# Attention block on eight cores: one program text for batches 1 to 15, and another prologue

### What is the reference?

```python
h = jnp.maximum(_layernorm(x, axis=-1), 0.0)          # x: 128 x 128 x 1024
# _L0_gnn_ref(h, wq, wv=adj, bv, wt=adj, bt, gamma, beta, mean, var); returns x + relu(t):
x_q = jnp.einsum('dc,bcn->bnd', wq, x)                # wq: 32 x 128
x_k = jnp.einsum('dc,bcn->bdn', wq, x)
energy = jnp.einsum('bnd,bdm->bnm', x_q, x_k)         # 1024 x 1024 a batch
attn = jax.nn.softmax(energy, axis=-1)
attn = attn / (EPS + attn.sum(axis=1, keepdims=True))
x_v = jnp.einsum('dc,bcn->bdn', wv, x) + bv[None, :, None]
x_r = jnp.einsum('bdn,bnm->bdm', x_v, attn)
t = jnp.einsum('dc,bcn->bdn', wt, x - x_r) + bt[None, :, None]
# then batch norm of t with mean, var, gamma, beta
# the output is  x + (h + relu(t))
```

### Which lines change?

The text for batch 1 goes and the loop runs from batch 1, with the pieces that would belong to batch -1 left out. With it go the early halves of batch 0's attend. u of batch 0 uses one PSUM bank instead of two. In the prologue the first weights are 168 columns instead of 384 (wq once instead of four times; the identity is made on GpSimd), the other weights are 128 columns and are sent before batch 1's x; the statistics of batches 1 and 2 stand at other places; work on the last weights and on g's low part moves from VectorE to GpSimd; TensorE's 16 warm-up matmuls are dealt out in three groups (8, 3, 5). Layer norm takes three GpSimd instructions instead of four. SPLIT is 4 and PARTS is 1, so the loop's tiles stay as they are.

```diff
-    WARM_UPS = 16
+    WARM_UPS = (8, 3, 5)
...
             sp.wait_ge(x_first, 16)
+            sp.dma_start(more_sb[:, :], more_weights).then_inc(more_in, 16)
             for b in range(1, SLOTS):
                 sp.dma_start(x_sb[:, b, :], x[b]).then_inc(x_in[b], 16)
-                if b == 1:
-                    sp.dma_start(more_sb[:, :], more_weights).then_inc(more_in, 16)
...
+            def warm_up(count):
+                for _ in range(count):
+                    pe.matmul(bank_a[:, :], idle_work[:, 0:P], idle_work[:, :], start=True, stop=True)
             pe.wait_ge(idle_ready, 1)
-            for _ in range(WARM_UPS):
-                pe.matmul(bank_a[:, :], idle_work[:, 0:P], idle_work[:, :], start=True, stop=True)
+            warm_up(WARM_UPS[0])
+            pe.wait_ge(setup_pool, CONSTANTS_DONE)
             pe.wait_ge(setup_dve, ABSMAX_DONE)
-            pe.matmul(max_rows, absmax[:, :], ident, start=True, stop=True).then_inc(max_turned, 1)
-            pe.wait_ge(setup_pool, CONSTANTS_DONE)
+            pe.matmul(max_rows, absmax[:, :], ident[:, :], start=True, stop=True).then_inc(max_turned, 1)
+            warm_up(WARM_UPS[1])
             pe.wait_ge(setup_dve, SPREAD_DONE)
             pe.matmul(max_all, ones[:, :], spread[:, :], start=True, stop=True).then_inc(max_spread, 1)
+            warm_up(WARM_UPS[2])
             pe.wait_ge(setup_dve, WQ_DONE)
             project_q(0, 0)
             project_q(0, 1)
-            pe.wait_ge(more_in, 16)
             pe.wait_ge(setup_dve, WT_DONE)
             pe.matmul(zpsum[0][:, 0:P], wv_sb, wt_f32[:, :], start=True, stop=True).then_inc(setup_pe, 1)
-            pe.matmul(zpsum[1][:, 0:P], bv_sb, wt_f32[:, :], start=True, stop=True).then_inc(setup_pe, 1)
-            for k in range(T):
-                if k == 2:
-                    pe.wait_ge(setup_act, LIMITS)
+            pe.matmul(zpsum[1][:, 0:P], bv_p.to_broadcast([P, P]), wt_f32[:, :], start=True,
+                      stop=True).then_inc(setup_pe, 1)
+            energies(0, 0)
+            energies(0, 1)
+            pe.wait_ge(setup_act, LIMITS)
+            pe.wait_ge(split_done, 2)
+            pe.matmul(bank_a[:, 0:P], all_32[:, :], g_abs[:, :], start=True, stop=False)
+            pe.matmul(bank_a[:, 0:P], ident[:, :], c_abs[:, :], start=False, stop=True).then_inc(limit_ready, 1)
+            energies(0, 2)
+            project_u(0, 0)
+            energies(0, 3)
+            project_u(0, 1)
+            energies(0, 4)
+            project_q(1, 0)
+            project_q(1, 1)
+            for k in range(5, T):
                 energies(0, k)
-                if k == 1:
-                    pe.wait_ge(setup_act, LIMITS)
-                    pe.wait_ge(split_done, 2)
-                    pe.matmul(bank_a[:, 0:P], all_32[:, :], g_abs[:, :], start=True, stop=False)
-                    pe.matmul(bank_a[:, 0:P], ident, c_abs[:, :], start=False, stop=True).then_inc(limit_ready, 1)
-                if k in (3, 4):
-                    if k == 4:
-                        pe.wait_ge(limit_step, 1)
-                    project_u(0, k - 3)
-                elif k == 6:
-                    project_q(1, 0)
-            attend(0, 0, range(HB))
-            project_q(1, 1)
-            attend(0, 2, range(HB))
-            attend(0, 0, range(HB, T))
-            attend(0, 1)
-            for k in range(T):
-                if k == 1:
-                    attend(0, 2, range(HB, T))
-                elif k == 2:
-                    attend(0, 3)
-                energies(1, k)
-                if k == 3:
-                    attend(0, 4)
-                elif k == 4:
-                    project_q(2, 0)
-                elif k == 5:
-                    attend(0, 5)
-                    project_q(2, 1)
-                elif k == 6:
-                    project_u(1, 0)
-                elif k == 7:
-                    attend(0, 6)
-                    project_u(1, 1)
-                    transform(0, 0)
-            for c in range(2, B):
+            for c in range(1, B):
                 energies(c, 0)
-                attend(c - 2, T - 1)
+                if has(c - 2):
+                    attend(c - 2, T - 1)
...
             dve.wait_ge(x_first, 16)
             stats(0, 0)
+            dve.wait_ge(x_in[0], 16)
+            stats(0, 1)
             dve.wait_ge(max_turned, 1)
-            done = step(dve.tensor_reduce(allmax[:, :], max_rows, AX.X, ALU.max))
-            dve.wait_ge(setup_dve, done)
+            max_done = step(dve.tensor_reduce(allmax[:, :], max_rows, AX.X, ALU.max))
+            aggregate(0)
...
-            dve.wait_ge(x_in[1], 16)
-            for g in range(2):
-                stats(1, g)
-            beta_done = step(dve.tensor_scalar(beta[:, :], wq_pow2, wq_pow2, 2.0 ** -18 * C * C, ALU.mult, ALU.mult))
-            aggregate(1)
...
             high_hidden(0)
-            dve.wait_ge(setup_dve, beta_done)
-            step(dve.tensor_scalar(nbeta[:, :], beta[:, :], -1.0, None, ALU.mult))
+            done = step(dve.tensor_scalar(mu[:, :], ipow2[:, 0:1], 2.0 ** 4 / C, None, ALU.mult))
+            assert done == MU_DONE
             low_hidden(0)
             high_hidden(1)
+            step(dve.tensor_scalar(neg_mu[:, :], ipow2[:, 0:1], -2.0 ** 4 / C, None, ALU.mult))
+            low_hidden(1)
+            scale_done = step(dve.tensor_scalar(nbeta[:, :], wq_pow2, wq_pow2, -2.0 ** -18 * C * C, ALU.mult, ALU.mult))
             dve.wait_ge(more_in, 16)
-            done = step(dve.tensor_scalar(wt_f32[:, :], wt_sb, ipow2[:, 0:1], 2.0 ** 9, ALU.mult, ALU.mult))
+            done = step(dve.tensor_scalar(wt_f32[:, :], wt_sb[:, :], ipow2[:, 0:1], 2.0 ** 9, ALU.mult, ALU.mult))
             assert done == WT_DONE
-            low_hidden(1)
             split_q(0, 0)
             split_q(0, 1, sta=False)
             split_q(0, 1, mov=False)
-            def low_g():
-                dve.wait_ge(setup_act, G_HIGH)
-                done = step(dve.tensor_tensor(g_lo[:, :], g_f32[:, :], g_hi[:, :], ALU.subtract))
-                assert done == G_DONE
-            for k in range(T):
-                row_max(0, k, {1: low_g, 2: limit_u, 5: lambda: invert_rowsum(0, 0)}.get(k))
-                if k == 4:
-                    add_c(0, 0)
+            both_stats(1)
+            aggregate(1)
+            dve.wait_ge(setup_dve, scale_done)
+            row_max(0, 0)
+            row_max(0, 1)
+            limit_u()
+            row_max(0, 2)
+            add_c(0, 0)
+            row_max(0, 3)
             add_c(0, 1)
-            split_q(1, 0, sta=False)
-            invert_rowsum(0, 1)
-            split_q(1, 0, mov=False)
+            row_max(0, 4)
+            both_stats(2)
+            aggregate(2)
+            invert_rowsum(0, 0)
+            row_max(0, 5)
+            split_q(1, 0)
+            row_max(0, 6)
             split_q(1, 1)
-            hi_done = step(dve.tensor_copy(wt_hi[:, :], wt_f32[:, :]))
-            dve.wait_ge(setup_pool, BN_DONE)
-            step(dve.tensor_scalar(t_scale[:, :], bn_scale[:, :], wt_pow2, 2.0 ** -9, ALU.mult, ALU.mult))
-            dve.wait_ge(setup_dve, hi_done)
-            done = step(dve.tensor_tensor(wt_lo[:, :], wt_f32[:, :], wt_hi[:, :], ALU.subtract))
-            assert done == DVE_DONE, done
-            dve.wait_ge(x_in[2], 16)
-            for g in range(2):
-                stats(2, g)
-            aggregate(2)
-            for k in range(T):
-                if k in (2, 4, 7):
-                    invert_colsum(0, (0, 2, 4)[(2, 4, 7).index(k)])
-                row_max(1, k)
-                if k == 2:
-                    low_prob(1, 0)
-                elif k == 5:
-                    split_q(2, 0)
-                    invert_rowsum(1, 0)
-                elif k == 6:
-                    split_q(2, 1)
-                    add_c(1, 0)
-                elif k == 7:
-                    dve.wait_ge(x_in[3], 16)
-                    for g in range(2):
-                        stats(3, g)
-                    aggregate(3)
-                    add_c(1, 1)
-            for c in range(2, B):
+            row_max(0, 7)
+            for c in range(1, B):
                 invert_rowsum(c - 1, 1)
-                low_ut(c - 1)
+                if has(c - 2):
+                    low_ut(c - 1, 0)
...
             high_q(0, 1)
-            hidden_f32(1)
-            hidden_high(1)
             act.wait_ge(setup_pe, 2)
...
             act.activation(g_abs[:, :], zpsum[0][:, 0:P], ACT.Abs, scale=mu[:, :]).then_inc(setup_act, 1)
             act.activation(c_abs[:, :], zpsum[1][:, 0:P], ACT.Abs, scale=mu[:, :]).then_inc(setup_act, 1)
-            for k in range(T):
+            softmax(0, 0)
+            hidden_f32(1)
+            hidden_high(1)
+            for k in range(1, T):
                 softmax(0, k)
-                if k in (4, 7):
-                    high_q(1, k // 7)
-            for k in range(T):
```

(138 more changed lines are left out.)

95 lines of the change are left out of this document (41 added, 54 removed).

### Where does the old version spend its time?

The page is one execution under the profiler, slowest core; times in us unless marked ns, Lnnn a source line. Parts: engine busy times, 40 slices in busy tenths (PEclk is TensorE's granted clock), DMA queues, the critical chain, the costliest instruction groups (busy, mean ns, idle before and its releaser), DMA issues.

```text
span 380.4 us, 8954 instructions; the slowest of 8 cores (377.1 to 380.4 us)
## 1 busy us (share of the span) xinstructions
PE 359.4 (94%) x3519; PEld 296.8 (78%) x3519; DVE 327.1 (86%) x696; ACT 310.4 (82%) x548; POOL 281.4 (74%) x251
## 2 busy tenths in 40 slices
PE   6578789999999999999999999999999999999995
PEld 2247657788888888887888888887888888888894
DVE  3798779999999999999999999999999998997711
ACT  1584877989898999999998999989998999969623
POOL 1653098999799797979788797979788797764911
PEclk9688899999999999999999999999999999999999
DMA  4321001020210303030200303030100101010111
GB/s 125 130 65 48 0 6 52 2 81 33 68 45 3 112 2 111 2 112 3 78 35 2 113 2 110 3 112 2 56 2 5 54 1 57 3 58 2 55 57 57
DMA packets 5370, 17.68 MB, mean 46 GB/s; under 512 B 592, under 2 KB 1104, under 8 KB 5328
## 3 DMA queue, kind: packets, MB, share of 16 engines
q1 hardware_dynamic: 5184, 16.91, 12.5%
q10 hardware_dynamic: 144, 0.20, 0.2%
HBM read 8.72 MB, written 8.39 MB: 45 GB/s over the span
## 4 chain that ended last, share of the span: by engine, by line
PE 84%; POOL 5%; ACT 3%; DVE 3%; DMA 3%; issue 1%; SPq 0%; POOLq 0%
PE zpsums L353 31%; PE energy L321 13%; PE zpsums L349 7%; PE zpsums L351 7%; PE zpsums L350 7%; PE bank_a L411 4%; PE bank_a L403 2%; PE bank_a L405 2%; PE bank_a L404 2%; PE bank_b L394 2%; PE bank_b L393 2%; PE bank_b L395 2%; DMA more_sb<-in_more 2%; POOL prob_pair L1023 2%; DVE energy L563 2%; DMA x_sb<-in_x 1%
## 5 line engine op out<-in xcount | busy, mean ns | idle before, releaser
L563 DVE TENSOR_SCALAR_CACHE_REDUCE energy<-energy,nbeta 128x1024 f32<-128x1024 f32 x126 | 161.9, 1287 | 12.8 <-PE energy L321 12.6
L353 PE MATMUL zpsums<-ut,prob 128*128 128x129 f32 x1016 | 141.8, 282 | 0.3 <-POOL ut L1013 0.3
L353 PEld LDWEIGHTS zpsums<-ut,prob 128*128 128x128 f32 x1016 | 124.7, 193 | 0.6 <-POOL ut L1013 0.4
L1023 POOL TENSOR_TENSOR prob_pair<-wide,prob_pair 128x1024 bf16<-128x1024 f32 x45 | 95.4, 2134 | 0.0
L351 PE MATMUL zpsums<-ut_hi,prob_pair 128*128 128x129 f16 x476 | 87.8, 220 | 0.0
L349 PE MATMUL zpsums<-ut_hi,prob_pair 128*128 128x129 f16 x476 | 87.7, 222 | 0.1
L350 PE MATMUL zpsums<-ut_lo,prob_pair 128*128 128x129 bf16 x476 | 87.7, 219 | 0.0
L820 ACT ACTIVATE wide<-energy,nbias_up 128x1024 f32<-128x1024 f32 x60 | 66.6, 1110 | 19.6 <-DVE nbias_up L568 19.6
L820 ACT ACTIVATE prob<-energy,nbias 128x1024 f32<-128x1024 f32 x63 | 70.4, 1117 | 11.2 <-DVE energy L563 11.2
L321 PE MATMUL energy<-q_mov,q_sta 128*128 128x512 f16 x252 | 76.4, 387 | 2.8 <-ACT wide L820 1.5
L1013 POOL TENSOR_TENSOR ut<-u_raw,ut 128x512 f32<-128x512 f32 (+1 forms) x33 | 38.7, 1173 | 32.6 <-DVE ut L594 30.4
(11 more groups left out here) (159 smaller groups left out, 596.4 us busy)
## 6 DMA issues: line engine op xcount, KB each, us to landing
x_sb<-in_x SPq DMA_DIRECT2D x15, 512.0 KB, 3.9
out_y<-xhy SPq DMA_DIRECT2D x15, 512.0 KB, 2.9
x_sb<-in_x SPq DMA_DIRECT2D x2, 256.0 KB, 5.1
out_y<-xhy SPq DMA_DIRECT2D x1, 256.0 KB, 2.6
out_y<-xhy SPq DMA_DIRECT2D x2, 128.0 KB, 1.9
first_sb<-in_first ACTq DMA_DIRECT2D x1, 192.0 KB, 5.1
more_sb<-in_more SPq DMA_DIRECT2D x1, 131.5 KB, 6.2
```

What stands on the lines that cost most here:

```text
L353: mm = pe.matmul(z, prob_f32(b, n)[:, cols], ut[:, b % 2, n, :], start=(n == 0), stop=(n == T - 1))
L563: lowest = dve.tensor_scalar(e_block(b, k)[:, :], e_block(b, k)[:, :], nbeta[:, :], None, ALU.mult, ALU.min, accum_out=nbias[:, k:k + 1])
L1023: pool.tensor_tensor(prob_lo(b, n), wide[:, n, :], prob_hi(b, n), ALU.subtract).then_inc(pool_lo_done, 1)
```

### How long did it take before?

| | |
|---|---|
| median time | 381.25 us (381.12 to 382.48) |
| the profiled execution's own time | 382.25 us |
| span of its slowest core | 380.4 us |
| spans of all cores | 377.1 to 380.4 us |
| mean granted TensorE clock, same core | 0.977 of full speed |
| TensorE busy (matmuls) | 359.4 us, 94% |
| VectorE busy | 327.1 us, 86% |
| ScalarE busy | 310.4 us, 82% |
| GpSimd busy | 281.4 us, 74% |
| chain of work that ended last | TensorE 84%, GpSimd 5%, ScalarE 3%, VectorE 3%, DMA 3% |

### What happened to the run time?

The edit saved 0.7% of the run time.

The kernel after takes 378.83 us (median; 378.75 to 379.07), the kernel before 381.27 us measured beside it: a ratio of 0.993 with a 95% interval of 0.991 to 0.9951, or 2.4 us less. Two executions of this study, of 404 and 405 us, in which the cores of one die had a lower granted clock (0.91 at the lowest), are left out of every time. In the profiled executions the slowest core went from 380.4 to 377.0 us and the mean of the eight cores from 378.3 to 376.4. The profiled execution of the kernel before took 382.25 us, 1 us above the median, and that of the kernel after 378.77, so differences between the two slowest cores come out about 1 us too large; the means of the eight cores are safer.

The account below looks back on a forecast made before the run. TensorE was taken to bound the loop from batch 2 on; batch 1's start at 37.2, 19.6 us of work and 1 to 2 us put batch 2 near 57.5 against 61.61, 4 us less: 377.0 us, 374.0 to 379.8.

Parts of the forecast that it names:

- The loop from batch 2 on stays as it is: From batch 2 to the end: program text unchanged apart from GpSimd's layer norm, TensorE busy all 20.42 us of a period.
- layer norm there is worth nothing: Loop from batch 2 on: GpSimd's saved layer-norm instruction gains nothing, as TensorE bounds the loop.
- The copy of hidden comes 1.7 us sooner: Prologue, VectorE: without batch 1's x wait and statistics, the float16 copy starts at about 10.6 us instead of 12.33.
- VectorE's first row maximum of batch 1 1.9 us sooner: Start of batch 1 on VectorE: first row maximum at about 36.2 us against 38.07.
- Batch 2 begins at 61.6 us in the kernel before and near 57.5 after: Start of batch 2 on TensorE: near 57.5 us against 61.61 before, 4 us less.
- TensorE starts on batch 1 in earnest at 37.2 us: Batch 1 on TensorE: work can start in earnest at about 37.2 us, after the second scaling of u.
- needs 19.6 us: Batch 1 on TensorE: seven attends, 12.5 us, plus energies, projections and one transform, 7.1 us.
- 1 to 2 us of low clock and filling: Batch 1 on TensorE: 1 to 2 us added to its work before batch 2 begins.
- The way to the other side: Batch 1 held back to 40 us, first loop 24 us: batch 2 begins 2 us later, 383 us; chance of slower 0.07.
- All of it is passed on to the end: From batch 2 to the end: the full TensorE passes on all 4 us of the earlier start.

### Why was the prediction right in direction and too large?

**Main cause.** The kernel became faster because its prologue brings batch 0's first energies (the first pair of matmuls of batch 0's 1024 x 1024 product) 3.1 us sooner, 13.3 instead of 16.4 us in the mean of the cores; 1.9 us of it are left at VectorE's first row maximum. With the new prologue and the old text of batch 1 the kernel took 379.64 us where the kernel before took 381.59; with the old prologue and the new text 380.64. By the ratios the prologue is worth 1.7 us and the text 0.9, and together they make up the measured 2.4 within its interval (1.9 to 3.4).

What the text gains lies in batch 2: in the kernel before TensorE waits there for the scaled values u, and without these waits its second and third energies are 3.7 instead of 4.8 us apart. What the text costs is a hole: TensorE is idle for over 4 us before batch 1 and works at half clock behind it. With dummy matmuls in that hole the kernel took 376.13 us, 2.7 us less than the kernel after.

In the prologue VectorE's copy of batch 0's hidden values comes 2.9 us sooner in the mean (11.6 to 8.7 us). By the traces 0.6 us of it is the earlier start of VectorE's work on the first weights, now 84 instead of 192 KB. Another 1.7 us lie between the weights' maxima and batch 0's mean: 1.1 because the matmul that turns the maxima no longer stands behind 16 warm-up matmuls, 0.6 from the order of batch 0's statistics. The shorter layer norm gives 0.2 us, and 0.4 come because batch 1's statistics no longer stand ahead of the copy. These parts aren't a sum of gains that could be had one by one. The copy comes when both the hidden values are there and what stands ahead of it is done: with batch 1's statistics put back ahead of the copies the kernel took 381.03 us (hidden values ready at 8.8, copy at 11.6), and with those statistics moved back in the old prologue 382.67 us against 381.42, since the hidden values were ready at 11.1 only. With the old, larger transfers put back the kernel took 380.4 us.

**The loop from batch 2 on stays as it is, and layer norm there is worth nothing.** The period is right: from batch 2's third energies to batch 3's third it is 21.34 us in both kernels. That the layer norm is worth nothing there fits with it, but no run changed the layer norm alone. In the prologue the shorter one takes about 1.2 us from its first to its last instruction against 1.4.

**The copy of hidden comes 1.7 us sooner, and VectorE's first row maximum of batch 1 1.9 us sooner, near 36.2 us.** The second number is right in the mean over the cores (35.9 to 34.0), on the slowest cores it is 38.07 to 34.99; the first is too small (2.9 in the mean). The wait for batch 1's x was named, and on the slowest core it is there (1.52 us). But only three of eight cores wait for it in the kernel before, and the wait behind the warm-up matmuls, which six cores have, is missing from the count. Batch 1's statistics were put between batch 0's row maxima; they stand ahead of the first, which is one reason why 3.1 us at the first energies are only 1.9 at the first row maximum. Nor did the count have that the cores differ and the time is that of the last: the statistics back in front of the copies cost 2.2 us in the time, though batch 1's first row maximum came only 0.8 us later in the mean (34.8 against 34.0).

**Batch 2 begins at 61.6 us in the kernel before and near 57.5 after, 4 us sooner.** This is the step that failed. The seven attends (TensorE's products with u, one for each of eight blocks) that the prediction counts for the kernel after end at batch 2's first energies. The 61.61 that it takes for the kernel before is batch 2's second pair, behind the eighth attend; the first starts at 59.39. The true pair of numbers is 59.39 to 56.75 on the slowest cores, 2.6 us, and in the mean 56.9 to 55.9, only 1.0. So the value after was forecast 0.75 us too late and the value before read 2.2 us too late, and the gain was put at 4.1. With 59.39 the same forecast of 57.5 would have given 1.9 us, or some 379.4 us, against the measured 378.83. The first row maximum of batch 2 (61.93), 24 us behind batch 1's, seemed to confirm the reading, but VectorE reached it late, two microseconds after its energies were done.

**TensorE starts on batch 1 in earnest at 37.2 us and needs 19.6 us, and 1 to 2 us of low clock and filling.** The 19.6 us hold: with the hole filled, batch 1's second energies are 19.6 us ahead of batch 2's first on all eight cores. The start was put too late; on the slowest core the second energies of batch 1 are at 34.92 us and the first attend at 35.75. The low clock was mis-sized: it makes 21.8 us of the 19.6 on that core and 22.0 in the mean, so it takes 2.2 to 2.4 us. And the terms as they stand sum to 57.8 to 58.8 us, not to 57.5. That 57.5 came within 0.75 us of the measured 56.75 is in part luck: the start was 2.3 us too late, the clock 0.7 too small (from the middle of its range), and 0.8 were lost in adding up.

**The way to the other side: batch 1 held back to 40 us, and 24 us for its first loop.** On TensorE the stretch from batch 1's first energies to batch 2's takes 21.7 us in the mean in the kernel before, which has 4.5 us of attends done ahead of it, 24.4 after, and 22.0 with the hole filled. So the 24 us are what batch 1 really took; it came to no loss because batch 1's first energies were at 31.5 us in the mean and its first row maximum at 34.0, not at 40.

**All of it is passed on to the end.** Right, and a little more came: the late GpSimd of the kernel before, seen only as a busy engine, had its price in batch 2, not in batch 1. There attend waits for the scaled u, and the new text takes 1.1 us off. So 1.0 us at batch 2's first energies became 2.1 at its third in the mean of the cores. That the forecast of 377.0 us wasn't further off than 1.8 us owes something to this gain, which was in no term of its sum.

**What stays open.** The shares of the prologue are read from the traces of the kernels with the old and the new start; no run moved the warm-up matmuls, the order of batch 0's statistics or the layer norm by itself, and one part can hide behind another. Which part of the new text removes the waits for u in batch 2, and what the single bank of u costs, wasn't taken apart either.

### What carries over to other kernels?

When a common program text replaces a hand-woven transition between batches, look at what the woven text did for TensorE: if it filled a hole, the hole returns, and its price is the idle time and the half-clock stretch behind it (here dummy matmuls bought the second back). Where eight cores load at once and the last one counts, take a first transfer to what is needed first, and put no work that waits for a later transfer ahead of the chain, nor a block of filler matmuls ahead of one whose result another engine waits for; read the waits of all cores, not of one. And before two traces are subtracted at a landmark, count the landmark's index in both (here the first and the second pair of energies of a batch lie 2.2 us apart).

### What did the runs show of the hardware?

The clock came as a surprise in size. In the kernel after, behind 4.43 us in which TensorE did nothing, then one pair of matmuls and another 1.84 us of nothing, the granted clock was 0.52 from 36 to 40 us, the lower of its two levels (1.2 GHz) for nearly all of it, with TensorE fully busy. The clock is still given as 1.00 in the idle stretch from 28 to 32 us; it is 0.50 from 33 to 39 and back at 1.00 from 40 on. With the holes filled but for 1.82 us (matmuls on zeros were enough) it stayed at 1.00, the 2.4 GHz level. The Trainium skill, in "TensorE: Matmul & The Clock Gate", section "What's actually happening", says that the throttled state is the default and activity releases it; these two traces agree, 0.52 against 1.00 in the same work.

With all eight cores at work and TensorE busy, the granted clock of the kernel after is 1.00 on every core from 44 to 370 us; a pair of 128x512 float16 matmuls takes 0.44 us to the next instruction (56.75 to 57.19), where at the lower level it took 0.83 (34.92 to 35.75).

The same load lands at different times on different cores. The 192 KB of first weights, with the old transfers put back, let VectorE start between 4.41 and 6.96 us in one execution, the 84 KB between 4.28 and 5.35. Over the four profiled kernels with each size the mean start is 5.3 us with 192 KB (4.28 to 6.96) and 4.7 with 84 KB (4.28 to 5.71). The Trainium skill, in "DMA: Bandwidth & Descriptors", section "Latency and other measured facts", gives 0.2 us for an access to HBM on average and 2 us at high load; a spread of 2.5 us in the start of the work that waits for the load is of that order, but no run here separates latency from bandwidth.
